# Routed mixture: a token table, a gather per tile, and result rows added in DRAM by an accumulating scatter

### What is the reference?

```python
def _expert_ffn(x, w1, wg, w2):
    return jax.nn.silu(x @ w1) * (x @ wg) @ w2
output = _expert_ffn(x, Ws1, Wsg, Ws2)
gate_probas = jax.nn.softmax(x @ gate_w + gate_b, axis=-1)
_, topk_idxs = jax.lax.top_k(gate_probas + biases, TOP_K)
topk_probas = jnp.take_along_axis(gate_probas, topk_idxs, axis=-1)
topk_probas = topk_probas / jnp.sum(topk_probas, axis=-1, keepdims=True)
for e in range(NUM_ROUTED):
    w_e = jnp.sum(topk_probas * (topk_idxs == e), axis=-1)
    output = output + _expert_ffn(x, W1[e], Wg[e], W2[e]) * w_e[..., None]
return output
...
x = _layernorm(x + _L1_ffn_ref(x, ...), axis=-1)
```

### What does the change do?

The two DRAM arrays by slot are gone. All tokens' rows are stored once (`rows`), and a table, made by small TensorE products of one-hot matrices, names the token of every slot; GpSimd gathers each tile's rows by it straight into SBUF. The weights are put in slot order in the same way and are applied when a tile's result leaves PSUM. A tile's rows are added to `sums` in DRAM by an indirect DMA with an add; `sums` was filled with the tokens' rows (the first sequence's with the shared expert added), and empty slots add to 128 rows behind them. Behind the tiles `sums` is loaded back. The router's inputs are loaded and split in the first block instead of the last, and of the clearing stores only one of 128 rows is left. Scratch tiles of the router lie in a weight slot that is filled later. The diff, cut:

```diff
-        self.xg, self.yg = (nc.dram_tensor(n, [TILES * P, D], F32, kind="Internal").ap() for n in ("xg", "yg"))
+        self.rows = nc.dram_tensor("rows", [B * S, D], F32, kind="Internal").ap()
+        self.sums = nc.dram_tensor("sums", [B * S + P, D], F32, kind="Internal").ap()
...
+            route.load(sp)
...
+            route.split(dve)
...
+    def name_tokens(self, pe):
+
+        out = self.c.PS[:, self.BANK, self.IDS:self.IDS + 2 * TILES]
+        pe.wait_ge(self.here_done, 1)
+        for i in range(3):
+            pe.wait_ge(self.row_done, i + 1)
+            for t in range(NT):
+                n = i * NT + t
+                last = pe.matmul(out, self.row[:, n, :], self.here[:, n, :], start=(n == 0), stop=(n == 3 * NT - 1),
+                                 skip_group_check=True)
+        last.then_inc(self.named, 1)
+
+    def weigh_slots(self, pe):
+
+        out = self.c.PS[:, self.BANK, self.SHARES:self.SHARES + TILES]
+        pe.wait_ge(self.weighed, 2)
+        for n in range(3 * NT):
+            for i in range(2):
+                last = pe.matmul(out, self.row[:, n, :], self.shares[:, n, i * TILES:(i + 1) * TILES],
+                                 start=(n + i == 0), stop=(n == 3 * NT - 1 and i == 1), skip_group_check=True)
+        last.then_inc(self.shared_out, 1)
...
+        flat3 = self.at32[:].rearrange("p c t -> p (c t)")
         link(v.tensor_reduce(self.at32[:], self.picked[:], AX.X, ALU.add))
-        v.tensor_copy(self.at[:], self.at32[:]).then_inc(self.placed, 1)
-
+        link(v.tensor_copy(self.ati[:], flat3))
+        v.tensor_scalar(self.tilei[:], self.ati[:], 7, None, ALU.logical_shift_right)
+        link(v.tensor_scalar(self.lowi[:], self.ati[:], P - 1, None, ALU.bitwise_and))
+        v.tensor_copy(self.tile[:], self.tilei[:])
+        link(v.tensor_copy(self.low[:], self.lowi[:]))
+        wide = lambda a, w: a.unsqueeze(2).broadcast_to([P, a.shape[1], w])
+        tiles = self.small[:, 8:8 + TILES].unsqueeze(1).broadcast_to([P, 3 * NT, TILES])
+        between()
+        link(v.tensor_tensor(self.here32[:], wide(self.tile[:], TILES), tiles, ALU.is_equal))
+        token = self.of.before32[:, P:P + NT].unsqueeze(1).unsqueeze(3).broadcast_to([P, 3, NT, TILES])
+        by = lambda a: a[:].rearrange("p (c t) j -> p c t j", c=3)
+        v.tensor_copy(self.here[:, :, TILES:2 * TILES], self.here32[:])
+        v.tensor_tensor(by(self.here)[:, :, :, 0:TILES], by(self.here32), token, ALU.mult).then_inc(self.here_done, 1)
+        for i in range(3):
+            some = slice(i * NT, (i + 1) * NT)
+            cells = self.small[:, 48:48 + P].unsqueeze(1).broadcast_to([P, NT, P])
+            v.tensor_tensor(self.row[:, some, :], wide(self.low[:, some], P), cells, ALU.is_equal).then_inc(self.row_done, 1)
+        self.tables(dve, row, column, one, link)
+
+    def name(self, dve):
+
+        v, bank = self.c.nc.vector, self.c.PS[:, self.BANK, :]
+        dve.wait_ge(self.named, 1)
+        link = lambda i: self.link(dve, i)
+        v.tensor_copy(self.tokens[:], bank[:, self.IDS:self.IDS + TILES]).then_inc(self.tokens_done, 1)
+        link(v.tensor_scalar(self.empty[:], bank[:, self.IDS + TILES:self.IDS + 2 * TILES], -1.0, 1.0, ALU.mult, ALU.add))
+        link(v.scalar_tensor_tensor(out=self.to32[:], in0=self.empty[:], scalar=self.of.before32[:, P + NT:P + NT + 1],
+                                    in1=bank[:, self.IDS:self.IDS + TILES], op0=ALU.mult, op1=ALU.add))
+        v.tensor_copy(self.to[:], self.to32[:]).then_inc(self.placed, 1)
...
-        link(v.tensor_tensor(self.by7[:], self.is7[:], one(self.base[0:1, :]), ALU.mult))
-        link(v.tensor_reduce(self.val7[:], self.by7[:], AX.X, ALU.add))
-        v.tensor_scalar(self.bases[:], self.val7[:], 16.0, None, ALU.mult).then_inc(self.tabled, 1)
...
+        link(v.tensor_reduce(self.weight[:], self.picked[:], AX.X, ALU.add))
+        weight = self.weight[:].rearrange("p c t -> p (c t)").unsqueeze(2).broadcast_to([P, 3 * NT, TILES])
+        link(v.scalar_tensor_tensor(out=self.share[:], in0=weight, scalar=self.SHARE, in1=self.here32[:],
+                                    op0=ALU.mult, op1=ALU.mult))
+        high, low = self.shares[:, :, 0:TILES], self.shares[:, :, TILES:2 * TILES]
+        v.tensor_copy(high, self.share[:]).then_inc(self.weighed, 1)
+        dve.wait_ge(self.weighed, 1)
+        v.tensor_tensor(low, self.share[:], high, ALU.subtract).then_inc(self.weighed, 1)
+
+    def slot_weights(self, dve):
+
+        dve.wait_ge(self.shared_out, 1)
+        self.c.nc.vector.tensor_scalar(self.by_slot[:], self.c.PS[:, self.BANK, self.SHARES:self.SHARES + TILES],
+                                       1.0 / (self.SHARE * XS * WS), None, ALU.mult).then_inc(self.weights_done, 1)
...
-            route.load(sp)
             for n in range(LOADS):
+                if n == 2:
+                    sp.dma_start(c.rows.rearrange("(t p) d -> p t d", p=P), c.X[:]).then_inc(rows_stored, 16)
                 e, i = divmod(n, 3)
                 need(sp, w_ready, n - 1)
                 if 1 <= e < NE:
@@ -673,30 +779,39 @@
                 else:
                     src = dram[i][NE - 1].rearrange("(k p) n -> p k n", p=P)
                 sp.dma_start(st[:, n % 2], src).then_inc(w_in[n % 2], 16)
+                if n == 5:
+                    tiles = c.sums[0:B * S].rearrange("(t p) d -> p t d", p=P)
+                    sp.wait_ge(added, QT)
+                    sp.dma_start(tiles, c.X[:]).then_inc(sums_stored, 16)
+            sp.wait_ge(summed, 16 * TILES)
+            for t in range(NT):
+                sp.dma_start(c.X[:, t, :], tiles[:, t, :]).then_inc(sums_in[t], 16)
             norm.store(sp)
...
-            pool.wait_ge(route.placed, 1)
-            for t in range(NT):
-                for i in range(3):
-                    nc.gpsimd.indirect_dma_start(c.xg[:], bass.IndirectOffsetOnAxis(ap=route.at[:, i, t:t + 1], axis=0),
-                                                 c.X[:, t, :], None).then_inc(scattered[t // QT], 16)
-            pool.wait_ge(w_ready, LOADS)
-            pool.wait_ge(route.tabled, 3)
-            for i in range(3):
-                if i < 2:
-                    limit = pool.value_load(route.bases[0:1, 5 + i:6 + i], min_val=16, max_val=16 * TILES)
-                    pool.wait_ge(stored, limit)
-                    pool.sem_inc(c.pool_passed, 1)
-                else:
-                    pool.wait_ge(stored, 16 * TILES)
-                for t in range(NT):
-                    n = NT * i + t
-                    need(pool, added, QT + n - YB + 1)
-                    nc.gpsimd.indirect_dma_start(yb[:, n % YB, :], None, c.yg[:],
-                                                 bass.IndirectOffsetOnAxis(ap=route.at[:, i, t:t + 1], axis=0)
-                                                 ).then_inc(got[n % YB], 16)
+            pool.wait_ge(rows_stored, 16)
+            pool.wait_ge(route.tokens_done, 1)
+            def gather(j):
+                need(pool, x_turned, j - XR + 1)
+                nc.gpsimd.indirect_dma_start(xg[:, j % XR, :], None, c.rows[:],
+                                             bass.IndirectOffsetOnAxis(ap=route.tokens[:, j:j + 1], axis=0)
+                                             ).then_inc(x_in[j % XR], 16)
+
+            def scatter(j):
+                pool.wait_ge(out_done, j + 1)
+                need(pool, summed, 16 * j)
+                nc.gpsimd.indirect_dma_start(c.sums[:], bass.IndirectOffsetOnAxis(ap=route.to[:, j:j + 1], axis=0),
+                                             yo[:, j % 2, :], None, compute_op=ALU.add).then_inc(summed, 16)
+
+            for j in range(TILES + XR + 2):
+                if j < TILES:
+                    gather(j)
+                if j == XR + 2:
+                    pool.wait_ge(route.placed, 1)
+                    pool.wait_ge(sums_stored, 16)
+                if j >= XR + 2:
+                    scatter(j - XR - 2)
...
             route.logits(pe)
             pe.wait_ge(w_ready, 2)
             shared_up(0, 0, 0)
+            route.counts(pe)
             shared_up(0, 1, 0)
-            route.counts(pe)
             shared_up(0, 2, 0)
             shared_up(0, 3, 0)
+            route.name_tokens(pe)
             pe.wait_ge(w_ready, 3)
             for q in range(QT):
                 shared_down(0, q, 0)
+            route.weigh_slots(pe)
             turn_x(0)
             pe.wait_ge(route.tabled, 2)
+            pe.wait_ge(route.weights_done, 1)
...
-            def load(j):
-                if j < 2:
-                    for b in range(B):
-                        act.wait_ge(scattered[b], 16 * 3 * QT)
-                else:
-                    act.wait_ge(x_turned, j - 1)
-                act.dma_start(xg[:, j % 2, :], c.xg[j * P:(j + 1) * P, :]).then_inc(x_in[j % 2], 16)
...
             def put(j):
                 act.wait_ge(down_done, j + 1)
-                need(act, stored, 16 * j)
```

(167 more changed lines are left out.)

### What did one profiled run look like?

How to read it: one execution, slowest core, us unless ns; L and a number is a source line. 1 busy time by engine, 2 the same in 40 slices (tenths; PEclk the granted TensorE clock), 3 DMA queues, 4 the chain that set the end, 5 groups by cost and what they waited for, 6 DMA issues and landing times. The chain is left out here.

```text
span 2376.2 us, 34190 instructions
## 1 busy us (share of the span) xinstructions
PE 2035.3 (86%) x11304; PEld 1208.4 (51%) x11304; DVE 1521.2 (64%) x2859; ACT 1058.3 (45%) x2238; POOL 523.8 (22%) x456
## 2 busy tenths in 40 slices
PE   6678887797899989995999999996698886599997
PEld 3344444344677757773454545453255543255553
DVE  4566667646677567765775848477699965344336
ACT  2344444323233323332553627273688893244331
POOL 1223221002233123330010101011545450400003
PEclk8799999798899979998999999998599997799998
DMA  8100000301111021102201110001800001555424
GB/s 323 65 24 23 0 1 1 111 36 53 38 44 44 0 68 45 44 22 78 59 30 36 37 36 18 1 1 37 197 1 1 1 1 56 208 186 186 134 76 151
DMA packets 106040, 147.05 MB, mean 62 GB/s; under 512 B 9694, under 2 KB 53022, under 8 KB 105902
## 3 DMA queue, kind: packets, MB, share of 16 engines
q1 hardware_dynamic: 93422, 116.96, 16.0%
q10 hardware_dynamic: 8640, 15.73, 1.9%
q0 software_dynamic: 3840, 12.59, 1.6%
HBM read 105.87 MB, written 36.18 MB: 60 GB/s over the span
## 5 line engine op out<-in xcount | busy, mean ns | idle before, releaser
L1076 POOL TENSOR_TENSOR wl<-stage,wh 128x512 fp32r<-128x512 f32 x80 | 117.3, 1496 | 394.4 <-DVE wh L1067 394.4
L1176 ACT ACTIVATE h<-PS,bup 128x512 f32<-128x512 f32 x64 | 44.1, 689 | 277.8 <-PE PS L79 277.8
L77 PE MATMUL PS<-XTh,wh 128*128 128x512 f16 x416 | 162.9, 392 | 1.8 <-DVE wl L2028 1.3
L78 PE MATMUL PS<-XTl,wh 128*128 128x512 f16 x416 | 162.4, 390 | 0.0
L79 PE MATMUL PS<-XTh,wl 128*128 128x512 f16 x416 | 161.6, 388 | 0.0
L1335 POOL TENSOR_TENSOR Zl<-z,Zh 128x512 f16<-128x512 f32 x32 | 51.1, 1598 | 492.9 <-ACT Zh L1496 492.9
L2631 ACT ACTIVATE P<-PS 128x512 f32<-128x512 f32 (+3 forms) x256 | 135.4, 529 | 22.7 <-PE PS L2557 19.8
L2460 POOL TENSOR_TENSOR PTl<-P,PTh 128x512 f16<-128x512 f32 (+2 forms) x128 | 116.3, 918 | 125.6 <-ACT PTh L2632 125.5
L2632 ACT ACTIVATE PTh<-PS 128x512 f16<-128x512 f32 (+3 forms) x256 | 136.5, 533 | 0.0
L2647 DVE TENSOR_REDUCE M<-PS 128x1 f32<-128x640 f32 (+3 forms) x128 | 127.1, 1013 | 4.3 <-PE PS L2533 4.3
L2460 DVE TENSOR_TENSOR PTl<-P,PTh 128x512 f16<-128x512 f32 (+1 forms) x128 | 96.1, 756 | 48.3 <-ACT PTh L2632 47.1
(11 more groups left out here) (370 smaller groups left out, 5956.2 us busy)
## 6 DMA issues: line engine op xcount, KB each, us to landing
stage<-in_ffn_W SPq DMA_DIRECT2D x18, 1024.0 KB
stage<-in_ffn_Wg SPq DMA_DIRECT2D x9, 1024.0 KB
stage<-in_ffn_Wup SPq DMA_DIRECT2D x16, 512.0 KB, 3.9
stage<-in_ffn_Wdn SPq DMA_DIRECT2D x16, 512.0 KB, 3.6
xg<-zero SPq DMA_DIRECT2D x1, 7680.0 KB
yg<-zero SPq DMA_DIRECT2D x1, 7680.0 KB
xg<-xg ACTq DMA_DIRECT2D x30, 256.0 KB, 2.8
yg<-yo ACTq DMA_DIRECT2D x30, 256.0 KB
```

What stands on the lines that cost most here:

```text
L77: pe.matmul(out, a[0], b[0], start=start, stop=False, skip_group_check=True)
L78: pe.matmul(out, a[0], b[1], start=False, stop=False, skip_group_check=True)
L1076: nc.gpsimd.tensor_tensor(piece(wl[q], ch), piece(st, ch), plain(piece(wh[q], ch)), ALU.subtract).then_inc(w_lo, 1)
```

### How fast was the old version?

| what | value |
|---|---|
| time, median of 3 | 2382.0 us (2381.21 to 2384.54) |
| the profiled execution's own time | 2377.95 us |
| its span | 2376.2 us |
| TensorE busy | 2035.3 us, 86% |
| VectorE busy | 1521.2 us, 64% |
| ScalarE busy | 1058.3 us, 45% |
| GpSimd busy | 523.8 us, 22% |
| last stage | from about 1981 us to the end |
| its tiles, one after another | from 2064.08 us, 8.64 us each |
| mean granted TensorE clock | 0.937 of full speed |

### What happened to the run time?

Run time went down by 1.3%.

The changed kernel took 2351.32 us (median of 4 runs, 2348.45 to 2352.2) against 2381.61 us for the kernel before (2381.08 to 2384.54): a ratio of 0.9868, 95% interval 0.9851 to 0.9885. The profiled execution took 2352.2 us.

What follows compares the result with a forecast made beforehand. TensorE's gapless tiles at 8.64 us each were taken as fixed, so only the work around them could change: 16 + 6.6 - 1 = 21.6 us off 2382, near 2361 us, range 2351 to 2371 us.

Steps and rivals of the forecast that it cites:

- First attention: Early stage, far from the tiles: the wait for the second key weights goes, about 16 us gained.
- the wait's 16.4 us: First attention: VectorE's wait for the second key weights, queued behind 15 MB of clearing stores; the load now lands in time.
- longer first block: First block, which takes in the router's inputs: it grows by about 1 us.
- Ahead of the tiles: Last stage before the first tile: gains and added work balance, counted as no change, give or take 7 us.
- earlier router inputs: Last stage, ahead of the tiles: the router's inputs are there earlier, by an estimated 5 us.
- freed 8.54 us of VectorE's idle time: After the shared expert's last sum: the 24 scatters leave the path, and 8.54 us of idle time with them.
- VectorE chain longer by 8 us: Ahead of the tiles: tables and one-hot rows lengthen VectorE's chain by an estimated 8 us.
- later split of the first expert's third weight: Ahead of the tiles: this split comes a few us later, and sums that shared products wait for come behind it.
- 6 us of small products: TensorE, before the first tile: 72 small products take an estimated 6 us.
- Behind the tiles: After the tiles: weighed sums leave VectorE, and ScalarE's wait for the last shared gate shrinks, 6.6 us gained.
- reload of the sums: Behind the tiles: reloading, some 6 us after the last scatter, fits under three shared products of TensorE.
- The way to slower: Tiles: accumulating scatters at 11 us instead of 8.64 would add 71 us, near 2432 us; chance of slower 0.05.

### Why the prediction's direction held and its sum fell short

**The main cause** of the gain, about 17 of 30.3 us, is not in the stage that the change is about. The two 7.5 MB clearing stores of the old DRAM arrays stood on SyncE's queue in front of the second key and query weights of the first attention. Issuing the key load took 14.69 us, and it landed 23.9 us after its issue where that stage's other key loads took about 3 us; VectorE waited 16.4 us for it, and TensorE stopped behind VectorE. With the stores gone the time from the issue of this load to that of the next key load fell from 78.66 to 61.54 us, by 17.1 us. The kernel before with the same stores only issued behind the loads took 2363.01 us against 2379.9, 16.9 us less; the changed kernel with the stores put back took 2372.79 us and kept 7.1 us of its gain. The Trainium skill says in "DMA: Bandwidth & Descriptors", section "Queues, rings and completion order", that on each DMA engine the descriptors of one issuer's ring are consumed in ring order. The traces agree: the load landed after 23.9 us behind the stores, and after about 3 us where none stood in front of it.

**First attention: right place, nearly the right size.** The forecast took the wait's 16.4 us as a gain of 16, less 1 us for a longer first block. The stores were worth 17.1 us. The stage as a whole gained 18.7, because the changed kernel was 1.7 us ahead when it issued the second key load, before any wait. From 13.4 to 30 and from 30 to 45 us TensorE's granted clock was 0.70 and 0.77 of full speed in the kernel before and 0.79 and 0.89 in the changed one; after a stop of 6.70 and 7.46 us its first products came 0.107 us apart until 23.2 us in the kernel before and until 21.5 in the changed one, and then 0.056 (its two levels, 1.2 and 2.4 GHz). With the stores moved behind the loads in the kernel before, the clocks stayed at 0.70 and 0.77 and the 1.7 us were missing; with the stores put back in the changed kernel they stayed at 0.79 and 0.89. So the stores do not explain the 1.7 us, and why the clock differs is open. The first block's end did not move (its successor's first key load is issued at 13.83 us before and 13.79 after), though with the router's inputs taken out of the changed kernel's first block that load was issued 0.8 us earlier.

**Ahead of the tiles: the step that failed.** The forecast set an estimated 5 us of earlier router inputs and the freed 8.54 us of VectorE's idle time against a VectorE chain longer by 8 us, a later split of the first expert's third weight and 6 us of small products, and called the balance no change. Measured from the stage's start, the first tile came 4.5 us earlier (79.4 against 83.9 us). The early inputs were worth 7.1 us, not 5: the first shared product came 14.1 us into the stage instead of 21.2. From there to the first tile the stage took 65.3 us instead of 62.7, so all the rest (token table, gather, slot weights in place of the 24 scatters) cost 2.6 us net. With the inputs' loads moved back into the last stage, and the rest of the change kept, the first tile came 8.6 us later than with early inputs, 4.0 later than in the kernel before, and the kernel took 2361.11 us instead of 2351.32. (In that kernel 2.0 us are lost ahead of the first shared product, because in the changed order ScalarE holds the first weight's split back for the late logits.) Other terms were mis-sized too: the 72 small products took 2.2 us, not 6. The third weight's split did come later, by 7.4 us measured from the first shared product (51.9 against 44.5 us), but the earlier start made up for it: from the stage's start it ended at 66.0 us against 65.6.

**Behind the tiles: right.** The weighed sums left VectorE, the last shared gate no longer waits (2.72 us instead of 9.27), and the stretch from the first tile on is 7.6 us shorter where 6.6 were forecast. The reload of the sums hid under TensorE's products as forecast.

**The way to slower did not come.** An accumulating scatter landed in 4.6 us, well inside a tile's 8.64 us.

**What stays open.** The forecast's sum was 21.6 us (2360.4 us, given as 2361). By the traces its three places gave -18.7 - 4.5 - 7.6 = -30.8 us, 9.2 more: 4.5 ahead of the tiles, 3.7 in the first attention and 1.0 behind the tiles. Of this 5.0 us came back in stages that the change does not touch, 3.6 in the second mixture round and 1.3 around it, so the spans differ by 25.8. The medians differ by 30.3 us. The 4.5 us between are that the profiled execution of the kernel before was 3.7 us faster than its median (2377.95 against 2381.61 us) and that of the changed kernel 0.9 slower (2352.2 against 2351.32). Which stretch of the kernel before varies between its runs was not measured, so these 4.5 us have no place in the traces.

### What carries over to other kernels?

Look at what a change lets you delete, also in stages far from it: a clearing store behind which a weight load queues cost more here (16.9 us by moving it alone) than the rework of the routing won in the last stage (4.5 + 7.6 us). Inputs that depend on nothing computed belong in an early block when the stage that reads them starts with a dependent chain: here, of 9.1 us at the stage's first shared product, 8.6 arrived at the first tile some 65 us later. Price many tiny matrix products from a row with the like of them, not from a guess per instruction: 72 of them took 2.2 us.

### What did the runs show of the hardware that was not expected?

The second mixture round, with the same 1048 products and no line changed, took 281.19 us in the kernel before and 280.99 in the changed kernel with the stores put back, the two that stop for the key weights early in the first attention. It took 284.83 us in the changed kernel, 284.81 in the kernel before with its stores moved and 285.31 in the changed kernel with late router inputs, which do not stop. Windows of that round in the kernel before and in the changed one (us; busy us and count of PE, PEld, DVE, ACT and POOL; granted clock, DMA share, GB/s):

```profile
830.73:1111.92 281.19, 250.52 (x1048) 191.10 (x1048) 191.23 (x276) 92.51 (x151) 79.74 (x56) 0.95 0.13 38
```

```profile
812.30:1097.13 284.83, 254.00 (x1048) 193.47 (x1048) 191.22 (x276) 92.60 (x151) 79.75 (x56) 0.94 0.12 38
```

VectorE and ScalarE are busy for the same time; TensorE's products take 3.5 us longer at a granted clock of 0.94 against 0.95. It went the other way too: with the stores put back, the first attention's last 2021 products took 308.14 us at 0.93, where the kernel before took 303.03 at 0.95. So a part of a gain or a loss can arise by the clock in a stretch that nobody touched. Each kernel has one profiled execution here, and why the clock falls differently was not tried.
